# Staging places for a ternary weight, and the place of some norms, in an attention and gated MLP kernel

**Profiler page.** One profiled execution on the slowest core, in us unless ns is written; L12 is line 12 of the kernel. 1 busy time (PEld: TensorE's weight loads), 2 busy tenths in 40 slices (PEclk: granted clock), 3 DMA queues, 4 the chain that ended last, 5 costly groups with the idle time before them and its releaser, 6 DMA issues.

```text
span 3428.1 us, 47103 instructions; the slowest of 8 cores (3392.7 to 3428.1 us)
## 1 busy us (share of the span) xinstructions
PE 3279.0 (96%) x15524; PEld 1392.5 (41%) x15524; DVE 1636.7 (48%) x2072; ACT 1087.2 (32%) x1893; POOL 232.4 (7%) x259
## 2 busy tenths in 40 slices
PE   5799999999999899999999999999999999996999
PEld 3333333333333233444444444444444444442444
DVE  5455566655666562224555545455555533442111
ACT  2267777777777786000000000000000000000000
POOL 1111111111111110000000000000000001110000
PEclk9999999999999999999999999999999999998999
DMA  7364464456446642315445455355455456664443
GB/s 205 99 148 131 132 157 132 132 142 169 130 131 157 161 149 82 90 39 181 166 166 177 169 176 180 99 139 137 132 141 139 120 157 199 206 195 161 138 153 118
DMA packets 232299, 500.22 MB, mean 146 GB/s; under 512 B 112000, under 2 KB 128512, under 8 KB 211072
## 3 DMA queue, kind: packets, MB, share of 16 engines
q1 hardware_dynamic: 103584, 374.50, 33.7%
q0 software_dynamic: 21584, 57.68, 8.9%
q10 hardware_dynamic: 106896, 65.03, 6.9%
HBM read 458.85 MB, written 56.10 MB: 150 GB/s over the span
## 4 chain that ended last, share of the span: by engine, by line
PE 82%; DMA 9%; DVE 4%; issue 3%; ACT 1%; SPq 0%; DVEq 0%; POOL 0%; ACTq 0%; POOLq 0%
PE px L797 36%; PE ring L694 13%; PE po L817 9%; PE ring L713 7%; PE psc L762 6%; DMA w3s<-w 6%; PE ring L698 6%; PE sc L743 5%; DMA xs<-x 2%; DMA qs<-qe 1%; DVE w3b L955 1%; DVE w3b L958 1%; PE ring L701 1%; PE po L828 1%; DVE cs L1017 1%
## 5 line engine op out<-in xcount | busy, mean ns | idle before, releaser
L797 PE MATMUL px<-XNT,wb 128*128 128x512 bf16 x5632 | 1217.6, 379 | 0.6 <-DVE small L1066 0.6
L797 PEld LDWEIGHTS px<-XNT,wb 128*128 128x128 bf16 x5632 | 551.4, 98 | 666.2 <-issue 2.9
L598 ACT ACTIVATE expb<-sc,small 128x512 bf16<-128x512 f32 (+3 forms) x1280 | 717.7, 625 | 271.7 <-PE sc L743 266.2
L694 PE MATMUL ring<-XNT,Wqk 128*128 128x512 bf16 x2048 | 519.4, 384 | 1.3 <-ACT XNT L577 1.3
L624 ACT ACTIVATE sgb<-px 128x512 f32<-128x512 f32 x176 | 105.1, 597 | 1295.3 <-PE px L797 1295.3
L1050 DVE TENSOR_TENSOR hidb<-sgb,px 128x512 bf16<-128x512 f32 x176 | 121.1, 688 | 573.8 <-PE px L797 573.7
L762 PE MATMUL psc<-expb,V 128*128 128x512 bf16 (+3 forms) x1280 | 348.2, 352 | 21.1 <-DVE expb L993 16.2
L817 PE MATMUL po<-w3b,hch 128*128 128x512 bf16 x1320 | 287.5, 381 | 31.4 <-DVE w3b L958 31.4
L817 PE MATMUL po<-w3a,hch 128*128 128x512 bf16 x1408 | 306.5, 381 | 3.8 <-DVE w3a L958 3.8
L698 PE MATMUL ring<-Wv,XNT 128*128 128x512 bf16 x1024 | 260.6, 386 | 8.6 <-DVE small L875 8.6
L694 PEld LDWEIGHTS ring<-XNT,Wqk 128*128 128x128 bf16 x2048 | 169.3, 98 | 232.6 <-issue 81.0
(11 more groups left out here) (76 smaller groups left out, 1811.2 us busy)
## 6 DMA issues: line engine op xcount, KB each, us to landing
gch<-w SPq DMA_DIRECT2D x176, 512.0 KB, 4.7
stg<-w SPq DMA_DIRECT2D x88, 1024.0 KB, 7.1
g<-w SPq DMA_DIRECT2D x44, 1024.0 KB, 6.1
hch<-hid_sc SPq DMA_DIRECT2D x64, 704.0 KB, 5.2
hid_sc<-hidb ACTq DMA_DIRECT2D x176, 128.0 KB, 3.3
w3s<-w SPq DMA_DIRECT2D x88, 256.0 KB, 3.8
w3s<-w POOLq DMA_DIRECT2D x88, 256.0 KB, 5.5
xs<-x SPq DMA_DIRECT2D x16, 1024.0 KB, 9.2
```

What stands on the lines that cost most here:

```text
L598: e.activation(expb[t % 3][:, h * 512:h * 512 + 512 - off], sc[t % 2][:, h * 512:h * 512 + 512 - off], AF.Exp, bias=negm[p % 2][:, h:h + 1 ...
L694: ins = e.matmul(ps[:, :], Wqk[a % 2][:, c:c + 128], XNT[:, (b * DT + m) * 512:(b * DT + m) * 512 + 512], start=first, stop=last)
L797: ins = e.matmul(pp[u % 4][:, :], wb[i % 4][:, dt * 128:(dt + 1) * 128], XNT[:, (lb * DT + dt) * 512:(lb * DT + dt) * 512 + 512], start=(d ...
```

**Timings so far.**

| | us |
|---|---|
| time, median | 3426.62 |
| time, lowest | 3424.56 |
| profiled execution, its own time | 3429.77 |
| its span (slowest core, core 6) | 3428.1 |
| spans of the eight cores | 3392.7 to 3428.1 |
| TensorE busy | 3279.0 (96%) |
| VectorE busy | 1636.7 (48%) |
| ScalarE busy | 1087.2 (32%) |
| GpSimd busy | 232.4 (7%) |

**Reference program.**

```python
def _quantize(w):
    gamma = jnp.mean(jnp.abs(w))
    return jnp.clip(jnp.round(w / (gamma + EPS)), -1.0, 1.0)
def _bitlinear(x, w):
    return jnp.matmul(x, _quantize(w).T)
def _L0_ffn_ref(x, w1, w2, w3):            # w1, w2: 5632 x 2048; w3: 2048 x 5632
    x1 = _bitlinear(x, w1)
    x2 = _bitlinear(x, w2)
    hidden = jax.nn.sigmoid(x1) * x2
    return _bitlinear(hidden, w3)
...
xn = _layernorm(x, axis=-1)
s = _L0_attn_ref(xn, ...)                  # q, k, v, rope, causal softmax, output projection
g = _silu(_L0_ffn_ref(xn, L0_ffn_w1, L0_ffn_w2, L0_ffn_w3))
x = x + s * g
```

**Change tried.** Three parts. The loads of w3's second half take turns on four staging places instead of two (for the last eight pieces on two, since the other two places are where the last tiles go). In the startup, the norm matmuls of the first two blocks of pair 0 stand behind V tiles 5 and 6, and the rest of the list is put in another order; the load of ScalarE's table stands behind the last k. The matmul for w3's threshold, and VectorE's arithmetic on it, come one unit later and use px2.

```diff
-    w3s = [AT(f"w3s{i}", [128, 512], F32, O_GAM + 2048 * i) for i in range(2)]
+    w3s = [AT(f"w3s{i}", [128, 512], F32, (O_GAM, O_GAM + 2048, O_EXP + 4096, O_R)[i]) for i in range(4)]
...
-    d_w3p = [SEM("d_w3p0"), SEM("d_w3p1")]
+    d_w3p = [SEM(f"d_w3p{i}") for i in range(4)]
...
             if lt >= 4:
                 startup_item("v", 0, lt - 4)
+            if lt in (9, 10):
+                startup_item("n", 0, lt - 9)
         startup_item("q", 0, lb)
         startup_item("k", 0, lb)
-    startup_item("v", 0, 12)
-    startup_item("n", 0, 0)
-    startup_item("v", 0, 13)
-    startup_item("n", 0, 1)
-    startup_item("v", 0, 14)
-    startup_item("v", 0, 15)
-    startup_item("n", 0, 2)
-    startup_item("n", 0, 3)
-    startup_item("m", 0, 0)
+    for (kind, b) in (("v", 12), ("v", 13), ("n", 2), ("v", 14), ("n", 3), ("v", 15), ("m", 0)):
+        startup_item(kind, 0, b)
...
+    def w3p_slot(j):
+
+        i = j - 2 * HT
+        if i < 2 * HT - 8:
+            return i % 4, i // 4 + 1, j - 2 if i < 2 else j - 4
+        return i % 2, (2 * HT - 8) // 4 + (i - (2 * HT - 8)) // 2 + 1, j - 4 if i < 2 * HT - 6 else j - 2
...
                 evict_qk(item)
+                if kind == "k" and b == 3:
+                    e.preload_act_table_set("natural_log_exp_and_others")
             elif kind == "m":
-                e.preload_act_table_set("natural_log_exp_and_others")
                 log_norm(0)
...
-            if u == U3 - 4:
+            if u == U3 - 3:
 
                 e.wait_ge(v_gs, 3)
                 e.wait_ge(v_hd, u - 3)
-                e.matmul(px1[u % 4][:, 0:1], ones_f[:, :], gs[:, 2:3], start=True, stop=True).then_inc(p_th, 1)
-                e.wait_ge(v_th, 3)
+                e.matmul(px2[u % 4][:, 0:1], ones_f[:, :], gs[:, 2:3], start=True, stop=True).then_inc(p_th, 1)
             for k, (pp, sem) in enumerate(((px1, p_f1), (px2, p_f2))):
...
+                if u == U3 - 3 and k == 1:
+                    e.wait_ge(v_th, 3)
...
             else:
-                e.wait_ge(d_w3p[j % 2], 16 * (j // 2 - HT + 1))
+                s, n, _ = w3p_slot(j)
+                e.wait_ge(d_w3p[s], 16 * n)
...
-            if lt == 11:
-                rope(0)
-            if lt == 12:
-                rope(1)
+            if lt in (11, 12):
+                norm(IDX[("n", 0, lt - 11)])
+                rope(lt - 11)
         evict_v(IDX[("v", 0, 11)])
         evict_v(IDX[("v", 0, 12)])
-        norm(IDX[("n", 0, 0)])
         rope(2)
         evict_v(IDX[("v", 0, 13)])
-        norm(IDX[("n", 0, 1)])
         rope(3)
+        norm(IDX[("n", 0, 2)])
         evict_v(IDX[("v", 0, 14)])
-        evict_v(IDX[("v", 0, 15)])
-        norm(IDX[("n", 0, 2)])
         norm(IDX[("n", 0, 3)])
         select(0)
+        evict_v(IDX[("v", 0, 15)])
         bound(0)
...
-                    e.wait_ge(p_th, 1)
-                    e.tensor_scalar(thv[:, 2:3], px1[(u + 1) % 4][:, 0:1], 0.5 / (H * D), 0.5e-8,
-                                    ALU.mult, ALU.add).then_inc(v_th, 1)
...
+            if u == U3 - 4:
+                e.wait_ge(p_th, 1)
+                e.tensor_scalar(thv[:, 2:3], px2[(u + 1) % 4][:, 0:1], 0.5 / (H * D), 0.5e-8,
+                                ALU.mult, ALU.add).then_inc(v_th, 1)
...
             ht, c0, _ = w3_piece(j)
-            e.wait_ge(v_q3, 2 * (j - 1))
-            e.dma_start(out=w3s[j % 2][:, :],
-                        in_=w3.ap()[ht * 128:(ht + 1) * 128, c0:c0 + 512]).then_inc(d_w3p[j % 2], 16)
+            s, _, prev = w3p_slot(j)
+            e.wait_ge(v_q3, 2 * (prev + 1))
+            e.dma_start(out=w3s[s][:, :],
+                        in_=w3.ap()[ht * 128:(ht + 1) * 128, c0:c0 + 512]).then_inc(d_w3p[s], 16)
```

More of the change, by code:

```diff
@@ L951, in w3_quant @@
             if j < 2 * HT:
-                e.wait_ge(d_w3s[j % 2], 16 * (j // 2 + 1))
-            else:
-                e.wait_ge(d_w3p[j % 2], 16 * (j // 2 - HT + 1))
-            e.tensor_scalar(dst, w3s[j % 2][:, :], nthv[:, 2:3], 1.0,
+                s = j % 2
+                e.wait_ge(d_w3s[s], 16 * (j // 2 + 1))
+            else:
+                s, n, _ = w3p_slot(j)
+                e.wait_ge(d_w3p[s], 16 * n)
+            e.tensor_scalar(dst, w3s[s][:, :], nthv[:, 2:3], 1.0,
                             ALU.is_ge, ALU.subtract).then_inc(v_q3, 1)
             e.wait_ge(v_q3, 2 * j + 1)
-            e.scalar_tensor_tensor(dst, w3s[j % 2][:, :], thv[:, 2:3], dst,
+            e.scalar_tensor_tensor(dst, w3s[s][:, :], thv[:, 2:3], dst,
                                    ALU.is_gt, ALU.add).then_inc(v_q3, 1)
@@ L1061, in dve_program @@
                     e.tensor_reduce(gs[:, 2:3], gacc[:, NG:NG + HT], AX.X, ALU.add).then_inc(v_gs, 1)
-                    e.wait_ge(p_th, 1)
-                    e.tensor_scalar(thv[:, 2:3], px1[(u + 1) % 4][:, 0:1], 0.5 / (H * D), 0.5e-8,
-                                    ALU.mult, ALU.add).then_inc(v_th, 1)
-                    e.wait_ge(v_th, 3)
-                    e.tensor_scalar_mul(nthv[:, 2:3], thv[:, 2:3], -1.0).then_inc(v_th, 1)
-                    e.wait_ge(v_th, 4)
+            if u == U3 - 4:
+                e.wait_ge(p_th, 1)
+                e.tensor_scalar(thv[:, 2:3], px2[(u + 1) % 4][:, 0:1], 0.5 / (H * D), 0.5e-8,
+                                ALU.mult, ALU.add).then_inc(v_th, 1)
+                e.wait_ge(v_th, 3)
+                e.tensor_scalar_mul(nthv[:, 2:3], thv[:, 2:3], -1.0).then_inc(v_th, 1)
+                e.wait_ge(v_th, 4)
             for j in range(p3_upto(u), p3_upto(u + 1)):
```

**Predicted.** The prediction took TensorE to bound the kernel, so time it stands still counts. Turn of the down projection 31, startup 8 and threshold 2 sum to 41 us, giving 3385 us, range 3373 to 3401.

**After the run.** The kernel now needs 1.3% less time.

The changed kernel takes 3383.45 us (median), against 3430.83 us for the kernel before beside it; the ratio is 0.9867, with a 95% interval of 0.9844 to 0.9889. The ratio leaves disturbed executions out, so it isn't exactly that of the two medians.

A forecast was written before the change was run, and what follows sets the result against it.

The forecast's parts named there:

- the last eight pieces: End of w3's second half: held to two places, they fall into the last two groups of six, with 19 us each.
- TensorE's single wait of 31.4 us at the turn to w3's second column half: Turn of the down projection: TensorE waits for w3's last ternary tile; four staging places give about 31 us back.
- six pieces with two places at 27 us: w3 loads before the turn: two pieces take some 9 us with two places in flight, so six take 27.
- four places would halve the time for six pieces: w3 loads before the turn: four places should halve the 27 us, so the last piece is ready before TensorE arrives.
- The way to no gain: w3 loads share bandwidth, land twice as late; wait stays near 30 us, earlier norms delay V: about 3427 us; no separate chance.
- The startup: End of the startup: norms taken earlier let GpSimd's second-half squares start near 140, for a gain of 8 us.
- The 7.30 us wait: End of the startup: TensorE stood still before two V tiles; all 7.30 us counted as gain.
- the 1.65 us counted for slow V tiles: End of the startup: two V tiles ran in 8.89 us, where one takes 3.62; 1.65 us counted as gain.
- The norms inside the layer norm: Startup: norms that VectorE now takes inside the layer norm, counted as a cost of about 1 us.
- The threshold: w3's threshold: a reduction and a handshake leave TensorE's path, hidden behind half a unit; gain about 2 us.

**Why the prediction was right.**

**The main cause is the four staging places.** The prediction said that TensorE's single wait of 31.4 us at the turn to w3's second column half came from loads whose two places came free too late, and would go. With the places alone the kernel ran at 0.9893 of the time before, and no core waited; with the two other parts of the change and two places, the wait was back at 16.6 to 35.9 us. VectorE makes a group of six pieces ternary in front of each output tile's product, and then waits for the tile; meanwhile loads run ahead only as far as there are places. TensorE takes 19.0 us a tile. With two places, four of the six pieces needed a load that started inside the group: from the group's first pass to its last it took a median of 19.1 us (groups 2 to 12 on the eight cores), and the tile's product and sum, 2.5 us, come on top, so VectorE fell behind: in groups 3 to 14 it never waited for a tile, on any core. With four places that median is 9.5 us, and with three, in the kernel otherwise as changed, 12.3 us; neither had a wait at the turn. Two groups from VectorE's timeline show it. Before, from one tile's product to the next, 22.3 us pass, 12.0 of them in waits for loads (the longest 6.39):

```profile
3007.05 1.23 DVE L1081 TENSOR_TENSOR po<-po,sob 128x1024 f32<-128x1024 f32 x1
...
3026.86 0.49 DVE L955 TENSOR_SCALAR w3b<-w3s,small 128x512 bf16<-128x512 f32 x1 [6.39 <-DMA w3s<-w]
...
3029.37 1.22 DVE L1081 TENSOR_TENSOR po<-po,sob 128x1024 f32<-128x1024 f32 x1
```

After, four pieces are done without a wait, the last two wait 0.57 and 2.55 us for their loads, and 5.62 us are left until the next tile; the last line is the last piece of all:

```profile
2810.38 1.23 DVE L1086 TENSOR_TENSOR po<-po,sob 128x1024 f32<-128x1024 f32 x1 [5.88 <-ACT po L642]
...
2822.42 0.48 DVE L962 TENSOR_SCALAR w3b<-w3s,small 128x512 bf16<-128x512 f32 x1 [2.55 <-DMA w3s<-w]
...
2829.38 1.23 DVE L1086 TENSOR_TENSOR po<-po,sob 128x1024 f32<-128x1024 f32 x1 [5.62 <-ACT po L642]
...
3050.58 0.75 DVE L965 SCALAR_TENSOR_TENSOR w3b<-w3s,small,w3b 128x512 bf16<-128x512 f32 x1
```

On the slowest core after, the last piece was ready at 3051.3 us and TensorE came at 3074.8: the last eight pieces, which share two places, cost nothing, as forecast (the last group holds four pieces, not six).

One step on this path was mis-sized and did no harm. The prediction put six pieces with two places at 27 us, from one pair of loads that took some 9 us; a group and its tile's product took 21 to 23 us (88 pieces in 311 to 338 us). At 27 us the 88 pieces would have taken 396 us instead of 330 on the slowest core, and the wait would have been some 66 us longer (an estimate); the sum took the measured wait itself. That four places would halve the time for six pieces was right: 19.1 us to 9.5.

**The way to no gain**, loads that share a bandwidth and land twice as late, did not come. With up to twice the loads in flight the median time from a load's issue to its landing went from 5.5 to 6.0 us on the slowest cores, and from 4.7 to 5.5 us before to 5.9 to 6.6 us after over all eight: a fifth more, not twice. With three places, which left no wait either, it was 4.9 to 5.5 us, as before. The Trainium skill, "DMA: Bandwidth & Descriptors", section "Anatomy of one DMA — SWDGE (gpsimd) path", gives a transfer a fixed cost of about 2 us beside its bytes, which for 256 KB makes an estimate of 2.6 us. The traces agree that most of the time doesn't go with the bytes (4.4 us when each load brought half of them), and measure about twice that estimate in this stretch.

**The startup was forecast at 8 us and gave about 8.5, in part by other terms than those counted.** From the last transpose to the first scores the eight cores took 40.1 to 40.7 us before and 30.1 to 32.9 us after; the mean fell from 40.2 to 31.8 us. The cause was as read: GpSimd's squares of the second half started at 147.96 us behind a norm matmul, and now start at 135.40 and 138.85. The 7.30 us wait did not vanish, though, as the prediction counted: 3.31 us of it stay, because the bank that the next V tile needs holds the sums of the third norm, and VectorE reads them only behind the last rope. That V tile still took 4.91 us where others take 3.6, at a granted clock of 0.73, so the 1.65 us counted for slow V tiles came back only in part. What made up for both are waits that the prediction had not counted, one of them 2.16 us in front of the bound's matmul:

```profile
165.63 0.41 PE L701 MATMUL ring<-sq,cst 128*64 128x512 bf16 x2 [1.31 <-DVE small L875]
168.20 0.35 PE L704 MATMUL ring<-small,ones_f 128*128 128x2 f32 x2 [2.16 <-DVE small L890]
```

In all, TensorE's waits in this stretch went from 12.1 to 4.6 us on the slowest cores. The norms inside the layer norm, priced at 1 us, cost nothing that shows (mean start of the last transposes: 125.5 us before, 124.9 after). So this term came out near the forecast partly by luck.

**The threshold was the term of the sum that was mis-sized**: forecast 2 us for a reduction and a handshake taken off TensorE's path, measured 5.0 us (MLP, first to last matmul start: 1221.9 us before on the slowest core, 1216.9 after; the changed kernel put back to two places gives 1216.9 too). Timeline of TensorE before, and granted clock (PEclk) in the stretch behind it:

```profile
2164.18 0.35 PE L788 MATMUL px<-small,ones_f 128*128 128x1 f32 x2 [3.69 <-DVE small L1061]
...
2165.16 15.01 PE L797 MATMUL px<-XNT,wb 128*128 128x512 bf16 x61 [0.63 <-DVE small L1066]
```

```profile
core 6: us, PE busy (x) PEld busy (x) DVE busy (x) ACT busy (x) POOL busy (x), PEclk, DMA share, GB/s
...
2164.00:2169.00 5.00, 4.19 (x13) 1.75 (x14) 0.31 (x2) 0.00 (x0) 0.00 (x0) 0.69 0.00 0
...
3086.00:3116.00 30.00, 0.00 (x0) 0.00 (x0) 12.76 (x20) 2.02 (x2) 4.29 (x8) 0.52 0.51 164
3116.40:3121.00 4.60, 4.47 (x11) 1.61 (x12) 2.13 (x2) 0.00 (x0) 0.00 (x0) 0.50 0.28 114
```

The waits and the small matmul kept the MLP's matmuls back for 4.7 us, and soon after they went on the clock fell to its lower level: four matmuls started 0.22 us apart, then eight 0.43 us apart, some 1.7 us more in all. After, 1.21 us of wait is left and the granted clock stays at 1.00 behind it. So about 3.2 us came from the waits and 1.7 us, which the prediction had left out, from the clock:

```profile
2168.04 10.30 PE L802 MATMUL px<-XNT,wb 128*128 128x512 bf16 x47 [1.21 <-DVE small L1068]
```

```profile
2168.00:2180.00 12.00, 11.96 (x56) 5.50 (x57) 5.08 (x5) 0.60 (x1) 0.00 (x0) 1.00 0.37 110
```

**The same was left out at the turn.** On the slowest core before, the 30 us of standing still took the granted clock to 0.52, and it was 0.50 in the first 4.6 us behind it; the second half's matmuls took 287.5 us before and 285.1 after. The prediction counted the wait alone, 2.4 us too little.

**That the forecast time is within 2 us of the measured one is luck.** Between the slowest cores the four stages with a gain gave 50.1 us where 41 were forecast: 3.0 more in the threshold, 2.6 behind the turn, 1.9 in the startup, and 1.6 up to the turn, where the first column half itself ran 1.2 us shorter, for a reason that stays open. Scatter between cores took 5.8 us back in the attention, which left 44.3 us.

**What to carry to other kernels.**

Where a consumer takes work in bursts of n pieces and stands still between them, count the places against n: what lies ready when the burst begins is at most the number of places, and for the other pieces the consumer waits on loads that start inside the burst. Then add up the burst, its loads' waits and the consumer's other work, and compare the sum with the time that the burst may take. Here two places for bursts of six were too few (21.6 us against 19.0) and three were enough (14.8 us). A wait on TensorE can cost more than its length: behind the waits of 31.4 and 4.7 us matmuls at the lower clock cost 2.4 and 1.7 us more. And where a wait differs from core to core, a metric of the slowest core gets what the slowest core waits: core 0 waited longest, 39.8 us, but core 6, with 31.4 us, set the time.

**What the runs showed of the hardware.**

The same program waited between 11.8 and 39.8 us at one place on the eight cores of one execution. The waits go with the time that the loads took to land: the three cores with 11.8 to 15.7 us of wait had medians of 4.7 to 5.0 us, the five with 24.0 to 39.8 us had 5.1 to 5.5. With two places put back in the changed kernel it was the same: 4.9 to 5.1 us on the five cores that waited 16.6 to 22.4 us, 5.5 to 5.6 on the three that waited 33.4 to 35.9. Why loads land later on some cores is not shown. With three places, which left no wait, the time for the 88 pieces differed by only 2.6 us between cores. The Trainium skill's first page, "Trainium Kernel Development and Optimization", section "Best Practices", advises two buffers to overlap transfers with compute; here two overlapped them and still left a wait of 11.8 to 39.8 us.

After a pause of 4.7 us, in which TensorE did almost nothing, four matmuls ran at full rate and the next eight at the lower of its two levels (1.2 GHz instead of 2.4); behind a wait of 31.4 us the first twelve were slow; behind one of 1.21 us none were. "TensorE: Matmul & The Clock Gate", section "Part 1: The HAM clock gate", in the Trainium skill says that the clock halves when the array idles, and this trace agrees: 0.52 was granted over the long wait, 0.50 just behind it.
